# Redrawing the tables that deal a kernel's small work over VectorE, ScalarE and GpSimd

**Trace summary.** The page is one execution under the profiler, slowest core; times in us unless marked ns, Lnnn a source line. Parts: engine busy times, 40 slices in busy tenths (PEclk is TensorE's granted clock), DMA queues, the critical chain, the costliest instruction groups (busy, mean ns, idle before and its releaser), DMA issues.

```text
span 788.9 us, 17943 instructions
## 1 busy us (share of the span) xinstructions
PE 728.0 (92%) x5853; PEld 339.1 (43%) x5853; DVE 674.6 (86%) x1962; ACT 632.4 (80%) x1374; POOL 586.0 (74%) x594
## 2 busy tenths in 40 slices
PE   7878797788999999999999999999999999998995
PEld 6632121223445454444545435453535555452225
DVE  7669898889889889898888898889988888889982
ACT  3777988879888878888888878888888887788870
POOL 4015778676998979697878888787978879698770
PEclk9997989789999999999999999999999999999798
DMA  9876122166244534232533434152234523320388
GB/s 262 282 209 220 38 70 67 33 163 178 37 120 148 146 91 101 77 111 72 152 102 112 118 111 124 26 155 99 47 116 136 154 86 99 106 66 22 76 107 169
DMA packets 58350, 90.86 MB, mean 115 GB/s; under 512 B 8961, under 2 KB 41345, under 8 KB 58257
## 3 DMA queue, kind: packets, MB, share of 16 engines
q1 hardware_dynamic: 43200, 75.21, 33.8%
q0 software_dynamic: 10784, 12.53, 7.0%
q10 hardware_dynamic: 4272, 1.98, 0.9%
HBM read 61.29 MB, written 28.06 MB: 113 GB/s over the span
## 4 chain that ended last, share of the span: by engine, by line
PE 53%; ACT 14%; POOL 13%; DVE 11%; issue 6%; DMA 2%; another core or an unknown queue 0%; DVEq 0%; SPq 0%; ACTq 0%; POOLq 0%
PE bank L996 21%; ACT U L848 7%; POOL W L693 7%; PE bank L1031 6%; DVE W L1342 6%; PE bank L1072 5%; PE bank L1011 5%; PE bank L1081 5%; PE bank L1036 4%; ACT W L869 3%; POOL W L682 2%; DVE junk_V L1334 2%; POOL weighted_y L657 2%; PE bank L920 2%; POOL sorted_x L632 2%
## 5 line engine op out<-in xcount | busy, mean ns | idle before, releaser
L1342 DVE SCALAR_TENSOR_TENSOR W<-bank,U 128x512 f32<-128x512 f32 (+1 forms) x512 | 300.7, 649 | 24.2 <-ACT U L848 18.7
L693 POOL TENSOR_TENSOR W<-W 128x1024 f32<-128x1024 f32 (+3 forms) x216 | 304.0, 1420 | 21.6 <-DVE W L1342 10.4
L996 PE MATMUL bank<-W,VS 128*10 128x512 f32 (+3 forms) x1536 | 299.7, 512 | 19.4 <-ACT W L869 8.0
L996 PE MATMUL bank<-U,usel 128*10 128x512 f32 (+3 forms) x1536 | 296.2, 510 | 0.0
L848 ACT ACTIVATE U<-bank 128x512 f32<-128x512 f32 (+1 forms) x512 | 251.5, 591 | 32.3 <-PE bank L1081 24.7
L1334 DVE TENSOR_SCALAR_CACHE_REDUCE junk_V<-bank 128x128 bf16<-128x128 f32 (+3 forms) x493 | 220.7, 493 | 50.4 <-PE bank L1072 40.6
L869 ACT ACTIVATE W<-W 128x1024 f32<-128x1024 f32 (+3 forms) x168 | 148.1, 904 | 8.5 <-POOL W L682 7.3
L682 POOL TENSOR_SCALAR_AFFINE_SELECT W<-W 128x512 f32<-128x512 f32 x127 | 81.5, 641 | 83.9 <-DVE W L1342 49.2
L1081 PE MATMUL bank<-QS,KS 48*128 48x512 bf16 (+3 forms) x768 | 133.7, 333 | 9.8 <-DVE W L1342 6.8
L840 ACT ACTIVATE junk_A<-bank 128x512 bf16<-128x512 f32 (+2 forms) x147 | 82.1, 563 | 55.6 <-PE bank L1072 46.6
L1072 PE MATMUL bank<-KS,QS 48*128 48x512 bf16 (+3 forms) x640 | 95.1, 327 | 6.3 <-DVE junk_V L1334 3.7
(11 more groups left out here) (166 smaller groups left out, 666.5 us busy)
## 6 DMA issues: line engine op xcount, KB each, us to landing
wb<-in_experts SPq DMA_DIRECT2D x39, 707.0 KB
qk_parts<-parts SPq DMA_DIRECT2D x8, 768.0 KB, 6.0
KS<-qk_parts SPq DMA_DIRECT2D x192, 32.0 KB
QS<-qk_parts SPq DMA_DIRECT2D x192, 32.0 KB
xt_all<-sorted_x SPq DMA_DIRECT2D x39, 130.0 KB
sorted_x<-xt_all SPq DMA_DIRECT2D x3, 1300.0 KB, 12.1
xn_row<-weighted_y POOLq DMA_DIRECT2D x6, 512.0 KB, 6.5
v_stationary<-vb SPq DMA_DIRECT2D x4, 640.0 KB, 5.0
```

Of the source, the lines that this page charges most:

```text
L693: pool.tensor_tensor(some, some, some, ALU.mult).then_inc(r_ready[n % NU], 1)
L996: last = pe.matmul(acc[32 * g:32 * g + VW, lo:HALF], usel[:, :] if of_u else VS[q % 2][:, j, :, g], (U if of_u else W)[n % NU][:, g, 0:HAL ...
L1342: vec.scalar_tensor_tensor(W[n % NU][:, g, 0:w], score(n, k), 0.0, U[n % NU][:, g, 0:w], ALU.max, ALU.mult).then_inc(w_done, 1)
```

**Old kernel.**

| what | value |
|---|---|
| median of 3 runs | 781.68 us (781.03 to 782.5) |
| span of the profiled execution | 788.9 us |
| TensorE busy | 728.0 us, 92% |
| VectorE busy | 674.6 us, 86% |
| ScalarE busy | 632.4 us, 80% |
| GpSimd busy | 586.0 us, 74% |
| chain that ended last | TensorE 53%, ScalarE 14%, GpSimd 13%, VectorE 11% |

**Computes.**

```python
xn = layernorm(x)
# attention, per batch b and head h
q, k, v = split(xn @ W_attn + b_attn)
s = q @ k.T
s = s - s.mean(-1)
s = s / (abs(s).mean(-1) + 1e-6) * score_gain      # over the whole row, not only its causal part
r = maximum(where(causal, s, -1000), 0) ** 4
att = r / (r.sum(-1) + 1e-6)
a = (att @ v) @ W_proj + b_proj
# experts: top 2 of 8 by gate logits, softmax of the two
expert(x) = silu(((x @ w1 + b1) * (x @ w2 + b2)) @ wg + bg) @ w3 + b3
out = x + a + sum(prob[e] * expert_e(xn))
```

**Modification.** Only tables change. In a quad of the middle ScalarE takes 11 of the 28 pieces in place of 9, in an early one 7 in place of 5, in the last 12 in place of 10; the order of the two engines within a step changes in places too. GpSimd's squares stay 16 of 24 in the middle, with the one of step 1 (2 x 384 elements) exchanged for one of step 2 (2 x 256); two in an early quad, one of them put a step later; 12 in place of 13 in the last. ROOM, the number of returns (or preparations of rows) that may start in each of the 12 units, goes from a sum of 10 to one of 11, over eight units in place of seven. One step of the experts' work is moved by one near the end.

```diff
-    PLAN = ["AV", "AV", "VVAV", "AVVA", "V", "AV", "VV", "V", "V", "AV", "VVVA", "AVV"]
-    PLAN_EARLY = ["VV", "VV", "VAVV", "VVVA", "V", "VA", "VV", "V", "V", "VV", "VVVA", "VVA"]
-    PLAN_LATE = ["AV", "AV", "VVVA", "AVVA", "V", "VA", "AV", "V", "V", "VV", "VAVA", "VVA"]
+    PLAN = ["AV", "AV", "VVAV", "AAVV", "V", "AV", "VA", "V", "V", "AV", "AAVV", "VVA"]
+    PLAN_EARLY = ["V", "VA", "AAVVV", "VVVA", "V", "VA", "VV", "V", "V", "VV", "AVV", "AVVV"]
+    PLAN_LATE = ["AV", "AV", "VAVA", "AVVA", "V", "AV", "AV", "A", "V", "VA", "VAVA", "VVA"]
...
-    POOL_SQUARES = [(0, 1), (0,), (0,), (0, 1), (0, 1), (1,), (1,), (0,), (0,), (0,), (0,), (0, 1)]
-    POOL_EARLY = [(), (), (), (), (1,), (1,), (), (), (), (), (), ()]
-    POOL_LATE = [(0,), (0,), (1,), (0, 1), (0, 1), (0,), (1,), (), (0,), (0,), (1,), (1,)]
+    POOL_SQUARES = [(0, 1), (), (0, 1), (0, 1), (0, 1), (1,), (1,), (0,), (0,), (0,), (0,), (0, 1)]
+    POOL_EARLY = [(), (), (), (), (1,), (), (1,), (), (), (), (), ()]
+    POOL_LATE = [(0,), (0,), (), (0, 1), (0, 1), (0,), (1,), (0,), (0,), (0,), (1,), ()]
...
-    WITHOUT = [38, 39, ..., 155, 167, 175]
+    WITHOUT = [38, 39, ..., 155, 167, 174]
...
-    ROOM = [0, 0, 2, 1, 1, 0, 2, 0, 2, 1, 0, 1]
+    ROOM = [1, 0, 1, 1, 1, 0, 3, 0, 1, 2, 0, 1]
```

More of the change, by code:

```diff
@@ L118, in layer_kernel @@
     FFN_FROM, FFN_TO = SCATTERS // PER_STEP + 3, ALL - 15
-    WITHOUT = [38, 39, 43, 47, 51, 59, 67, 71, 74, 75, 81, 83, 91, 95, 103, 106, 107, 110, 111, 117, 119, 127, 130, 131, 134, 135, 139, 143, 155, 167, 175]
+    WITHOUT = [38, 39, 43, 47, 51, 59, 67, 71, 74, 75, 81, 83, 91, 95, 103, 106, 107, 110, 111, 117, 119, 127, 130, 131, 134, 135, 139, 143, 155, 167, 174]
     TWICE = [42, 49, 86, 94, 100, 122, 138, 149]
```

**After the run.** The kernel now needs 0.71% less time.

The kernel went from 780.82 us to 775.43 us (medians of 6 runs each), a ratio of 0.9929 with a 95% interval of 0.9916 to 0.9943: 0.71% faster, about 5.4 us.

The account below looks back on a forecast made before the run. TensorE was taken to bound the kernel from 230 to 600 us, with at most about 8.8 us left; a quarter of its waits there, about 2.2 us, and nothing from the early quads gave 779.5 us, range 773.5 to 785.5.

Parts of the forecast that it names:

- The sum: Whole kernel: about 2.2 us gone from TensorE's waits in the middle, no gain in the three early quads.
- In the three early quads I count no gain.: Quads 0 to 2: 4.8 us more work on ScalarE offsets what VectorE gets back, so no gain.
- Equal loads of VectorE and ScalarE: From 140 to 170 us: ScalarE (24.88) and VectorE (24.68) are loaded alike, and no engine alone is the limit.
- A part of 8.8 us: Middle, 230 to 600 us: at most about 8.8 us left to win on TensorE, a quarter of the waits, about 2.2, gone.
- the balance of VectorE and ScalarE: Each middle quad: about 1.4 us off VectorE and 1.6 us onto ScalarE, so the two stand about level.
- GpSimd's smaller square and spread returns: Middle quads: GpSimd swaps a 1.466 us square for a smaller one; returns over eight units, not seven; affects TensorE through waits.
- The rival: ScalarE's 4.8 us lengthen early and late quads, three returns delay GpSimd's middle squares: about 785.0 us; slower by over 0.2%: 0.31.

**Why the prediction was right in direction and too small.**

- **Direction and range.** Forecast were 779.5 us, a range from 773.5 to 785.5 and faster as the likeliest case; measured were 775.43 us. The sum was too small: 2.2 us were counted, 5.4 came.
- **The main cause.** The gain comes from GpSimd's work (which squares and returns it does, and when), not from the pieces that went from VectorE to ScalarE. With two entries of GpSimd's squares changed and no piece moved (an early one a step later, the one of the last step dropped), the kernel took 777.15 us against 780.47 (ratio 0.9964, 0.9950 to 0.9977; ratios are those on record for the runs and not quotients of the medians), about half of the 0.71%. With only the middle's tables changed, those of pieces, squares and returns, it took 778.88 against 780.80 (0.9981); with only the returns changed (0.9979, 0.9968 to 0.9991) or only the middle's exchanged square (0.9978, 0.9961 to 0.9996) it gained as much. With all the tables of pieces changed and GpSimd's left alone it took 779.97 against 780.47 (0.9993, 0.9976 to 1.0010), which is no change that can be told. A kernel with all of GpSimd's tables and none of the pieces' was not run, so whether the pieces add something beside them stays open.
- **The step that was missing: the end.** The sum had no term for the last quad and what follows it. In the last step GpSimd no longer squares, so it issues its two last accumulating transfers 0.82 us behind VectorE's last product and not 2.51 us; they fill the DMA engines, and VectorE, which waits for the small loads of the sums, goes on 4.37 us behind their issue and not 5.95. The stretch from the last product to the end went from 24.25 to 22.16 us with that entry. In seven traces with the square and three without it the wait behind the issue of the loads is 5.92 to 6.41 and 4.05 to 4.37 us, the stretch 23.15 to 24.40 and 21.38 to 22.16 us. In the traces this is the largest single piece of the result; its size in timed runs is less sure, as the last quad's tables alone, which hold this entry, gave 0.9984 (0.9971 to 0.9996). The Trainium skill, page "DMA: Bandwidth & Descriptors", section "Issuing engines are not separate DMA queues", says that transfers run on the same 16 engines and mix, whichever engine started them. The trace agrees: in 2 us of that wait 39 packets of the queue of the loads passed among 673 of GpSimd's.
- **"In the three early quads I count no gain."** This step failed by an entry that was not priced. For the pieces it was right: two pieces moved to ScalarE where they stand left 780.36 us (0.9996, 0.9979 to 1.0013), since in quad 1 0.69 us less in step 1 came back as 1.28 us more in step 2. But the early tables together, pieces and square, gave 0.9984 (0.9970 to 0.9998). Equal loads of VectorE and ScalarE were read as no engine being the limit, yet step 8 is set by ScalarE. GpSimd's square had left ScalarE less to do ahead of a step that waited for TensorE anyway; one step later it shortens step 8, from 3.84 to 3.00 us. How much of that each early quad keeps is less sure: 116.7 us for the three quads with that entry alone in them, 117.4 and 117.8 with the new pieces too, 117.7 to 118.9 in five kernels without it, one execution each, and 121.0 with the new pieces and the old square.
- **"A part of 8.8 us" in the middle.** The prediction took a quarter of the time that TensorE was not busy there, with no row that says why a quarter, and named the balance of VectorE and ScalarE beside GpSimd's smaller square and spread returns. The size came near by luck: 2.2 us counted, 0.19% of 780.8 or 1.5 us measured, 1.05 us of it in the traces between quads 2 and 13. Of the reasons only GpSimd's showed: with the new pieces but GpSimd's old tables that stretch was 0.3 to 0.6 us longer. It was the backlog of GpSimd in quad 13 above all, where a return moved into a gap had the scaling of the attention's result begin 1.2 us earlier and TensorE's wait of 0.6 us for the squares behind it went.
- **The rival.** It said that ScalarE's 4.8 us in the early quads land on the path and that three returns in a unit hold up the squares: 785 us. The second did not show: with the new returns alone the kernel was 0.21% faster. Of the first something did: with the pieces alone the early quads took 121.0 us, longer than in any other kernel of the experiments, but the kernel as a whole was not slower (0.9993).

**What to carry to other kernels.**

When a table deals work over engines, price each entry at the step where it stands: which engine ended that step, and what stands behind the entry in its engine's queue. Equal loads say little here: VectorE and ScalarE became level and nothing that can be told came of it, while one square of 0.61 us in front of the last transfers cost about 2 us. Look at the last instructions of every engine that also issues transfers, and change one stage at a time: here a gain of 0.7% was three gains of about 0.2%.

**What was not expected of the hardware.**

A busy TensorE hid time. Quad 4 (the fifth) with the old tables and with the middle's new ones, windows (length, busy us of TensorE, its weight loads, VectorE, ScalarE and GpSimd, granted clock, DMA share, GB/s):

```profile
226.07:271.82 45.75, 45.26 (x381) 22.64 (x377) 41.34 (x116) 38.42 (x88) 39.30 (x46) 1.00 0.49 140
```

```profile
225.27:270.37 45.10, 44.63 (x379) 22.73 (x377) 40.02 (x104) 40.35 (x101) 39.54 (x46) 1.00 0.50 141
```

The quad became 0.65 us shorter while TensorE's idle time stayed at 0.49 and 0.47 us, at the full clock and with the same matmuls in the program (a few records are missing): the busy time itself shrank. So idle time was no upper bound of what could be won, as the prediction took it to be. The Trainium skill, page "Perfetto Trace Analysis", section "Identifying the Most-Contended Engine", says that the busy time of matmuls is a bad measure of how near a kernel is to its limit, as they are pipelined. The two rows agree: 45.26 and 44.63 us busy for the same matmuls.

At the full clock the quads of the middle repeat almost exactly: quad 5 took 45.55 or 45.56 us in the kernel before and in four others with its tables of the middle. The last quad doesn't: with the same new tables it took 38.42 us in one kernel and 36.76 us in another, at a mean granted clock of 0.87 and 0.95, so in the first TensorE's clock stood longer at the lower of its two levels (1.2 GHz in place of 2.4):

```profile
717.70:756.12 38.42, 34.05 (x280) 8.69 (x273) 32.54 (x88) 35.41 (x85) 31.66 (x28) 0.87 0.61 95
```

```profile
715.10:751.86 36.76, 31.41 (x277) 8.33 (x273) 32.35 (x89) 35.20 (x85) 31.63 (x27) 0.95 0.64 100
```

These 1.66 us alone are a third of the whole result, so the early and the last quads are judged by medians and not by one trace.
